# A stationary tile of 4 columns made 128 columns wide where a row of maxima is turned in an attention kernel

### What does this kernel compute?

```python
def _L0_conv_ref(x, w_qkv, w_proj, b_proj):
    B, C, H, W = x.shape                      # 8, 384, 32, 32
    N = H * W
    tokens = x.reshape(B, C, N).transpose(0, 2, 1)
    qkv = (tokens @ w_qkv.T).reshape(B, N, 3, nh, hd).transpose(2, 0, 3, 1, 4)
    q, k, v = (qkv[0], qkv[1], qkv[2])
    attn = jnp.einsum('bhnd,bhmd->bhnm', q, k) * SCALE
    attn = jax.nn.softmax(attn, axis=-1)
    out = jnp.einsum('bhnm,bhmd->bhnd', attn, v)
    out = out.transpose(0, 2, 1, 3).reshape(B, N, C)
    out = out @ w_proj.T + b_proj
    return out.transpose(0, 2, 1).reshape(B, C, H, W)
...
x = x + _L0_conv_ref(_gn(x), L0_conv_w_qkv, L0_conv_w_proj, L0_conv_b_proj)
```

### What does the change do?

The tile of the negated maxima is 128 columns wide for each of its two buffers instead of 4. It is set to zero once, at the start of VectorE's program; the maxima are still written into the first 4 columns. The product with the identity thus has a stationary operand of 128 columns and writes 128 rows of PSUM instead of 4, and the copy takes the first 4 of them as before. The first half's way is as it was.

```diff
-        max_neg = sb("max_neg", [P, 2, QT], F16)
+        max_neg = sb("max_neg", [P, 2, P], F16)
...
         def row_bank(n):
-            return (o_ps[(n + 1) % 2][:] if row_with_values(n) else sm_ps[0][:])[0:QT, 0:P]
+
+            return (o_ps[(n + 1) % 2][:] if row_with_values(n) else sm_ps[0][:])[:, 0:P]
...
-                nc.vector.tensor_copy(max_t[:, n % 2, :], row_bank(n)).then_inc(row_ready, 1)
+                nc.vector.tensor_copy(max_t[:, n % 2, :], row_bank(n)[0:QT, :]).then_inc(row_ready, 1)
...
-                nc.vector.tensor_scalar(first_neg[:, :, FIRST_SHIFT] if n == 0 else max_neg[:, n % 2, :], max_row[:, n % 2, :], -1.0 / SHIFT_UNIT, P_GAIN / SCALE / SHIFT_UNIT,
+                nc.vector.tensor_scalar(first_neg[:, :, FIRST_SHIFT] if n == 0 else max_neg[:, n % 2, 0:QT], max_row[:, n % 2, :], -1.0 / SHIFT_UNIT, P_GAIN / SCALE / SHIFT_UNIT,
                                         ALU.mult, ALU.add).then_inc(max_ready, 1)
...
             nc.vector.memset(v_sb[:, :, :, 2 * D:VW], 1.0).then_inc(const_done, 1)
+            step(nc.vector.memset(max_neg[:], 0.0))
             first_zeros = step(nc.vector.memset(first_neg[:], 0.0))
```

### What does the profiler show before the change?

One profiled execution on the slowest core, in us unless ns is written; L12 is line 12 of the kernel. 1 busy time (PEld: TensorE's weight loads), 2 busy tenths in 40 slices (PEclk: granted clock), 3 DMA queues, 4 the chain that ended last, 5 costly groups with the idle time before them and its releaser, 6 DMA issues. The chain is left out here.

```text
span 193.2 us, 4854 instructions; the slowest of 8 cores (191.4 to 193.2 us)
## 1 busy us (share of the span) xinstructions
PE 174.1 (90%) x1832; PEld 92.8 (48%) x1832; DVE 151.4 (78%) x353; ACT 130.6 (68%) x210; POOL 123.7 (64%) x131
## 2 busy tenths in 40 slices
PE   0049997999999999999999999999999999999993
PEld 0046442663265454546466555454445545545641
DVE  3369989564777778779878889898899998986354
ACT  2039485345777787878688788889899989673310
POOL 7000069402267829693969599899999999999200
PEclk9999999699999999999999999999999999999998
DMA  5892004442020101020101010010010000000025
GB/s 155 240 313 107 0 18 107 140 106 63 5 61 26 39 24 41 10 59 25 40 25 38 24 43 4 26 39 2 23 42 4 0 3 2 4 0 3 2 109 217
DMA packets 6655, 10.55 MB, mean 55 GB/s; under 512 B 1512, under 2 KB 2664, under 8 KB 6632
## 3 DMA queue, kind: packets, MB, share of 16 engines
q1 hardware_dynamic: 6632, 10.25, 17.9%
HBM read 3.93 MB, written 1.57 MB: 29 GB/s over the span
## 5 line engine op out<-in xcount | busy, mean ns | idle before, releaser
L1074 POOL TENSOR_TENSOR p_lo<-p_f 128x512 f16<-128x512 f32 x71 | 88.8, 1261 | 33.9 <-ACT p_f L701 33.4
L701 ACT ACTIVATE p_f<-score_ps 128x1024 f32<-128x1024 f32 x64 | 65.3, 1020 | 3.7 <-PE score_ps L558 3.7
L862 DVE CUSTOM_DVE_ANT_0 pair_max<-sm_ps,excess 128x512 bf16<-128x512 f32 x64 | 44.1, 689 | 9.6 <-ACT excess L724 8.8
L724 ACT ACTIVATE excess<-sm_ps 128x512 f32<-128x512 f32 x64 | 38.3, 598 | 18.5 <-PE sm_ps L524 16.6
L876 DVE TENSOR_TENSOR p_lo<-p_f 128x512 f16<-128x512 f32 x57 | 49.7, 873 | 0.7 <-ACT p_f L701 0.7
L576 PEld LDWEIGHTS o_ps<-v_sb,p_f 128*128 128x128 bf16 x512 | 37.3, 97 | 15.2 <-issue 10.3
L576 PE MATMUL o_ps<-v_sb,p_f 128*128 128x97 f16 x512 | 44.4, 205 | 0.0
L578 PE MATMUL o_ps<-v_sb,p_lo 128*128 128x49 f16 x512 | 42.7, 185 | 0.0
L558 PE MATMUL score_ps<-qk,kx 48*128 48x512 f16 x128 | 38.7, 381 | 0.0
L552 PE MATMUL score_ps<-qx,kx 112*128 112x512 f16 (+1 forms) x128 | 38.1, 379 | 0.4 <-DVE v_sb L832 0.4
L578 PEld LDWEIGHTS o_ps<-v_sb,p_lo 128*128 128x128 f16 x512 | 37.1, 96 | 0.8
(11 more groups left out here) (144 smaller groups left out, 273.8 us busy)
## 6 DMA issues: line engine op xcount, KB each, us to landing
p_f<-w_qkv_t SPq DMA_DIRECT2D x3, 576.0 KB, 9.7
x_res<-x SPq DMA_DIRECT2D x6, 256.0 KB, 6.7
out<-x_res SPq DMA_DIRECT2D x6, 256.0 KB, 2.1
qk<-qk SPq DMA_DIRECT2D x12, 96.0 KB, 2.3
qx<-qk SPq DMA_DIRECT2D x11, 96.0 KB, 2.2
kx<-qk SPq DMA_DIRECT2D x11, 96.0 KB, 2.3
wp_st<-w_proj_t SPq DMA_DIRECT2D x1, 576.0 KB, 10.9
qx<-qk SPq DMA_DIRECT2D x5, 64.0 KB, 2.0
```

What stands on the lines that cost most here:

```text
L701: nc.scalar.activation(p_f[:, r:r + 2, :].rearrange("p r n -> p (r n)"), score_all[:, b * HALF:(b + 2) * HALF], ACT.Exp, scale=SCALE)\
L724: nc.scalar.activation(excess[:, k % 2, :], sm_ps[0][:], ACT.Relu).then_inc(excess_ready, 1)
L862: nc.vector.tensor_tensor_reduce(pair_max[:, k % 2, :], sm_ps[1][:], excess[:, k % 2, :], 1.0, LEAST, ALU.add, ALU.max, max_row[:, n % 2, ...
L1074: nc.gpsimd.tensor_tensor(p_lo[:, r, :], p_f[:, r, :], p_hi[:, r, :], ALU.subtract).then_inc(plo_pool, 1)
```

### How long did it take before?

| | before |
|---|---|
| time, median of 3 runs | 196.25 us (195.94 to 196.39) |
| profiled execution, its own time | 195.04 us |
| profiled execution, span of the slowest core | 193.2 us (cores: 191.4 to 193.2) |
| TensorE busy | 174.1 us, 90% of the span |
| VectorE, ScalarE, GpSimd busy | 78%, 68%, 64% |
| idle time of ScalarE ahead of `excess` (L724) | 18.5 us, of it 16.6 until the maxima's product (L524) on TensorE |
| idle time of ScalarE ahead of the exponential (L701) | 3.7 us, all until the scores' product (L558) on TensorE |
| granted TensorE clock, mean | 1.0 on six cores, 0.987 and 0.988 on two |

### Faster or slower?

Run time went up by 0.52%.

The changed kernel took 196.94 us in the median against 196.31 us of the kernel before, measured side by side; the ratio is 1.0052 with a 95% interval from 1.0029 to 1.0076, so it is slower by about half a per cent, or 1 us. The forecast was 194.1 us.

A forecast was written before the change was run, and what follows sets the result against it. The prediction took TensorE, busy for 90% of the span, to set the pace in the loop. From 196.25 us, less 2.5 us for 15 turns, plus 0.3 us taken back, it got 194.05 us, given as 194.1, range 193.3 to 195.6 us.

The forecast's parts named there:

- the turn's price is the change of shape: TensorE's 15 turns: two switches between 128 and 4 columns, some 0.09 us each; keeping 128 saves 0.15 to 0.18 us per turn.
- TensorE sets the pace: In the loop: TensorE is busy 90% of the span, its largest wait 2.1 us, so the turn's price is on the path.
- the other engines take back 0.3 us: Middle of the loop: VectorE, ScalarE and GpSimd are nearly full and take back about 0.3 us of the 2.5 us saved.
- the memset costs nothing: VectorE's program while it waits for x: the one added memset costs nothing.

### Why was the prediction wrong?

The forecast was that a stationary tile of 128 columns instead of 4 shortens each of the 15 turns of the maxima on TensorE, and with them the time, by 2.5 us less 0.3 us that the other engines take back. Measured was 0.5% more time (ratio 1.0052, interval 1.0029 to 1.0076).

**The main cause.** The change bought nothing because TensorE's saving, 2.6 us, was given back inside the loop, with 0.2 us more. Of these 2.8 us about 2.1 were lost where TensorE waits for VectorE's maxima, since VectorE's operations are stretched by GpSimd's, some of them more than before now that the faster turn had changed when they start and, in the costliest case, which of the two engines starts first. The other 0.7 us were lost in waits for VectorE's copy of the turned rows. That is why there was no gain; that the time even rose by 0.5% is mostly not in the loop, and stays open (below). The numbers: the loop took 130.00 us before and 130.17 us after, on all eight cores alike. With GpSimd's share of the low parts cut to 4 columns, the same change took the loop from 127.50 to 125.46 us. With the 0.18 us that a turn had saved filled again by products that nobody reads, the loop was 130.12 us, no longer than with the fast turn.

**That the turn's price is the change of shape, some 0.09 us on each side: right as far as the runs show.** From the last value product to the next score product it was 0.26 us with 4 columns and is 0.08 us with 128, where the forecast had 0.15 to 0.18 us less per turn. The gaps of 0.11 and 0.15 us became 0.02 and 0.06. The Trainium skill's page "TensorEngine Tiling (Array Packing)", under "Key Properties", says that going from one tiling mode of the array to another drains TensorE. The trace agrees as far as it goes: the gaps stand on both sides of the 4-column product, and are gone when its shape is that of its neighbours. That the 4-column product counts as another mode is not shown by itself.

**That TensorE sets the pace, so that its saving is the time's: wrong, and this is the step that failed.** It was drawn from a busy share of 90% and from one row of the waits, 2.1 us in four waits for the maxima. That row counts matmuls alone. The same waits seen at the weight loads are 5.6 us in ten before, and 7.9 us in 13 after. Busy time hides such waits too, as the matmuls' modelled ends overlap: two score products of 512 columns start 0.22 us apart, and each is shown as 0.38 us. TensorE, ScalarE and VectorE are a ring here: the product for the maxima needs the bank that VectorE empties, VectorE needs what ScalarE made of the product before. What TensorE gains in a turn, it largely waits at the next products of that ring. In seven of the 15 turns this is direct: the next product for the maxima waits until VectorE has copied the turned rows out of the same PSUM bank, and in four of the seven it starts 0.75 us behind the turn in either kernel, though the scores start 0.09 us sooner after it. With the saved time filled by products that nobody reads, 2.7 us more of TensorE's work than in the changed kernel, the loop was 0.05 us shorter than there.

**That the other engines take back 0.3 us: mis-sized, 2.8 us were taken.** The estimate knew the engines as nearly full, but not that the length of VectorE's operations depends on when they start. Three kinds grew though what they compute was not changed: the differences of keys (k_diff, 48x512) by 1.4 us in sum, the negated maxima by 0.7, the low parts by 0.6. One k_diff alone cost 0.89 us: before, it began 0.13 us ahead of a GpSimd operation and took 0.42 us; after two turns had each become 0.18 us shorter it began 0.02 us behind one and took 1.31 us, and the product that needed the maxima behind it came 0.89 us later. With just the first two turns at 4 columns again, k_diff was back at 0.42 us and the loop at 129.44 us, 0.73 less than with all turns fast.

The Trainium skill's page "SBUF — State Buffer", under "Who interferes with whom", says that a VectorE instruction with two inputs in SBUF contends with a GpSimd instruction that reads SBUF, and of VectorE's two-port modes that whoever issues first keeps the shared ports for its whole instruction while the other is blocked. The trace agrees, and shows the same order for k_diff, which has two inputs in SBUF: k_diff was never above 0.43 us once GpSimd had little to do, and ended 0.28 us behind GpSimd's end where it came second. VectorE's maxima operation reads one input from PSUM, and stayed at 0.69 us in all kernels.

**That the memset costs nothing, since VectorE waits for x: right for the loop.** The wide tile and its memset without the wide turn gave a loop of 130.07 us, though a time of 0.4% more.

**What stays open.** The loop explains 0.17 us of the measured 1 us. The median span of all cores didn't grow (192.7 us in the changed kernel, 192.8 and 192.6 us in two later sets of executions of the kernel before). What grew is, for one part, the longest span of an execution (194.3 us against 194.1 and 193.9) and, for another, the time beyond it: the device time exceeded the longest span by 2.35 us in the median, against 1.74 and 1.84 us. The first part goes with a stretch at half the clock ahead of the loop: 13 of 19 executions of the changed kernel had a core whose mean granted clock was below 0.985, and 7 of 21 and 5 of 16 of the kernel before; in the profiled one core 0 ran 6.8 us at 1.2 GHz just ahead of the loop and began it 1.3 us later than its neighbour, core 1. No profile shows the second part, as it lies outside the spans. It is not the memset's place nor the moved tiles: with the wide tile placed so that no other one moves, its memset late, and the turn still 128 columns wide, the ratio was 1.0061 (1.0018 to 1.0103), with 2.56 us beyond the longest span. Nor is it the fast turn by itself: with the wide tile and a turn of 4 columns the ratio was 1.0037 (1.0008 to 1.0067), with 1.77 us beyond the longest span, while with the 128-column turn filled up by products that nobody reads it was 0.9989 (0.9957 to 1.0021), with 1.73 us. These last two ran on another chip than the one before them, so the chip may have a part in it. No common cause is known, and chance isn't ruled out.

### What carries over to other kernels?

A gap on the busiest engine is worth its length only if no other engine's chain ends at the next wait: read the waits at the weight loads as well as at the matmuls, look which bank the next product needs and who must empty it, and fill the gap's place with products that nobody reads to see what its time is worth. Where two engines compete, a shift of 0.15 us upstream can turn which one goes first, and cost several times what was saved (0.89 us here, for two turns of 0.18); compare the durations of unchanged instructions before and after, by name. An experiment that takes the competing engine's work away tells how much of a lost gain was lost to it.

### What did the runs show that was not expected?

- The loop repeats within 0.05 us over eight cores, and so does each collision in it, while the start-up scatters by about 1.5 us. A change of 0.1% in the loop can be seen in the trace where the time can't show it.
- GpSimd's competition costs the kernel before 2.5 us (loop 130.00 against 127.50 us with its low parts cut), and the changed kernel 4.7 us (130.17 against 125.46).
- One kind of operation that grew was one of 4 elements per partition: the negated maxima took 0.17 us alone and up to 0.79 us beside GpSimd.
- The half-clock stretch ahead of the loop is 3.4 or 6.8 us long in the traces (34.2 to 41.0 us on core 0 of the changed kernel), and comes in cores whose neighbours, with the same program, don't have it.
